# Factorization network: the first block's shifted rows turned on TensorE, and the layers of the first blocks interleaved

**Profile.** The page is one execution under the profiler, slowest core; times in us unless marked ns, Lnnn a source line. Parts: engine busy times, 40 slices in busy tenths (PEclk is TensorE's granted clock), DMA queues, the critical chain, the costliest instruction groups (busy, mean ns, idle before and its releaser), DMA issues.

```text
span 2613.6 us, 32227 instructions
## 1 busy us (share of the span) xinstructions
PE 2446.3 (94%) x8112; PEld 1498.9 (57%) x8112; DVE 2256.6 (86%) x2478; ACT 1755.5 (67%) x2402; POOL 1970.6 (75%) x1206
## 2 busy tenths in 40 slices
PE   0599999999999999999999999999999999999999
PEld 0365565656556565655656565565656556566643
DVE  0499989989888998989899998989999898999961
ACT  1477777767767776777677676767767676776731
POOL 6678788787878878787887877788787778855630
PEclk9899999999999999999999999999999999999999
DMA  2644453444445344444544443444445344444400
GB/s 61 164 114 123 113 139 108 129 111 130 107 112 138 106 127 115 126 111 119 132 112 124 112 135 101 120 131 113 124 112 136 100 122 129 113 122 115 123 34 1
DMA packets 195438, 298.23 MB, mean 114 GB/s; under 512 B 41342, under 2 KB 55934, under 8 KB 195196
## 3 DMA queue, kind: packets, MB, share of 16 engines
q1 hardware_dynamic: 175364, 292.16, 40.2%
q0 software_dynamic: 19968, 5.15, 2.4%
q10 hardware_dynamic: 8, 0.01, 0.0%
HBM read 287.33 MB, written 9.84 MB: 114 GB/s over the span
## 4 chain that ended last, share of the span: by engine, by line
POOL 50%; issue 22%; DVE 12%; PE 7%; ACT 5%; SPq 2%; DMA 1%; DVEq 0%; POOLq 0%; ACTq 0%
POOL p_lo L433 33%; POOL emb L422 17%; DVE prod L702 7%; PE acc L828 4%; ACT p_hi L538 3%; DVE prod L682 2%; ACT hid L508 2%; DVE d_lo L713 2%; PE acc L883 1%; DVE stage L708 1%; SPq L355 1%; DMA x_copy<-x_scratch 1%; PE hid L874 1%; PE hid L872 1%; SPq L338 1%
## 5 line engine op out<-in xcount | busy, mean ns | idle before, releaser
L433 POOL TENSOR_TENSOR p_lo<-prod,p_hi 128x1024 fp32r<-128x1024 f32 x576 | 1372.7, 2389 | 392.4 <-ACT p_hi L538 386.6
L702 DVE TENSOR_TENSOR prod<-hid,x_copy 128x1024 f32<-128x1024 f32 x1024 | 1227.3, 1214 | 120.2 <-POOL p_lo L433 65.2
L828 PE MATMUL acc<-prod,w_sb 128*128 128x512 f32 (+1 forms) x2688 | 1230.8, 594 | 0.1
L538 ACT ACTIVATE p_hi<-prod 128x1024 fp32r<-128x1024 f32 x576 | 608.2, 1056 | 266.0 <-DVE prod L702 261.0
L828 PEld LDWEIGHTS acc<-prod,w_sb 128*128 128x128 f32 (+1 forms) x2688 | 505.5, 190 | 465.7 <-issue 428.0
L508 ACT ACTIVATE hid<-acc,b_sb 32x512 f32<-32x512 f32 x1024 | 659.7, 644 | 136.9 <-DVE prod L702 112.0
L422 POOL DMA_INDIRECT emb<-tbl_in,ids_tile x624 | 597.1, 957 | 155.0 <-issue 129.1
L828 PE MATMUL acc<-p_hi,w_hi 128*128 128x512 f32 x1152 | 554.7, 481 | 0.8 <-ACT p_hi L538 0.8
L546 ACT ACTIVATE d_hi<-stage 128x512 fp32r<-128x512 f32 x512 | 305.6, 597 | 292.5 <-DVE stage L708 284.6
L828 PE MATMUL acc<-p_hi,w_lo 128*128 128x512 f32 x1152 | 451.5, 392 | 0.0
L828 PE MATMUL acc<-p_lo,w_hi 128*128 128x512 f32 x1152 | 367.9, 400 | 69.2 <-POOL p_lo L433 67.9
(11 more groups left out here) (34 smaller groups left out, 705.0 us busy)
## 6 DMA issues: line engine op xcount, KB each, us to landing
x_copy<-x_scratch SPq DMA_DIRECT2D x1280, 128.0 KB, 3.0
x_shift<-x_scratch SPq DMA_DIRECT2D x448, 234.0 KB
emb<-tbl_in,ids_tile POOLq DMA_INDIRECT x624
x_scratch<-x_t SPq DMA_DIRECT2D x64, 78.0 KB
x_scratch<-x_t SPq DMA_DIRECT2D x64, 40.0 KB
z_scratch<-z SPq DMA_DIRECT2D x32, 64.0 KB
x_copy<-w_split_in SPq DMA_DIRECT2D x1, 1664.0 KB
x_copy<-z_scratch SPq DMA_DIRECT2D x2, 768.0 KB, 5.4
```

What stands on the lines that cost most here:

```text
L433: nc.gpsimd.tensor_tensor(p_lo[:, at, :, :], prod[:, pos, :, :], p_hi[:, at, :, :].bitcast(F32), ALU.subtract).then_inc(lo_ready, 1)
L538: nc.scalar.activation(p_hi[:, index % P_RING, :, :], prod[:, pos, :, :], ACT.Copy).then_inc(hi_ready, 1)
L702: nc.vector.tensor_tensor(prod[:, slot, :, :], left.unsqueeze(1).to_broadcast([P, PAIR, COLS]), x_copy[:, r % XC, pair * PAIR:(pair + 1) * ...
L828: return nc.tensor.matmul(bank, w, rhs, start=first, stop=last)
```

**Old kernel.**

| what | value |
| --- | --- |
| device time, median of 3 runs | 2614.64 us (2614.57 to 2616.45) |
| profiled execution, span | 2613.6 us |
| TensorE busy | 2446.3 us, 94% |
| VectorE busy | 2256.6 us, 86% |
| GpSimd busy | 1970.6 us, 75% |
| ScalarE busy | 1755.5 us, 67% |

**Computes.**

```python
def layers(x, W0, W1, W2, b0, b1, b2):      # x: (2048, 39, 16), the gathered rows
    h, outs = x, []
    for i, S in enumerate([128, 128, 128]):
        Wr = Ws[i].reshape(39, h.shape[1], S)
        out = jax.nn.relu(jnp.einsum('bfd,bgd,fgs->bsd', x, h, Wr) + bs[i][None, :, None])
        if i != n_layers - 1:
            h, direct = (out[:, :S // 2], out[:, S // 2:])
        else:
            direct = out
        outs.append(direct)
    return jnp.sum(jnp.concatenate(outs, axis=1), axis=-1)
e = jnp.stack([tbl_0[ids[:, 0]], ..., tbl_38[ids[:, 38]]], axis=1)
z = layers(e, W0, W1, W2, b0, b1, b2)
h = jnp.concatenate([z, dense_ctx], axis=1)
h = jnp.maximum(h @ W_top1 + b_top1, 0.0)
h = jnp.maximum(h @ W_top2 + b_top2, 0.0)
y = h @ W_top3
```

**Modification.** Block 0's shifted rows no longer come through the scratch. Three ScalarE and three VectorE copies lay out its four dimensions wrapped round (`wrapped`, in the room of `direct01`), TensorE transposes seven windows of four dimensions into the banks of `hid`, and ScalarE copies each pair of windows into the N slots of `prod` (`x_first`), where VectorE reads them. ScalarE spreads dimensions 0 to 3 first, and the other twelve after the first pair of windows; only that second copy frees `emb` for the second tile's gathers. SyncE writes block 0's rows, loads its wide copies, and then writes and loads block 1's shifted rows. Layer 0 of blocks 1 and 2 (products, transposes of blocks 2 and 3, contraction) goes after slot 6 of layer 1 of blocks 0 and 1. The second tile's gathers are spread 18 ahead of the steps, 6 in the first step (one after each low part from the third) and 15 in the second (two after each low part from the second). From the third step on the order is that of before.

```diff
 GATHERS = (12, 12, 11, 4)
-FIRST_GATHERS = 31
+EARLY_GATHERS = (18, 6, 15)
...
 FIRST_AFTER = (5, 6, 8, 9)
+EARLY_FIRST_AFTER = 6
+EARLY_READ1_AFTER = (3, 5, 5)
+EARLY_READ0_AFTER = (3, 5, 5)
+EARLY_SUM01_AFTER = 3
+EARLY_EMB_AFTER = 7
+WRAP = FIELDS + (K0 - 1) * DELTAS
 assert all(KINDS[1][i] != "D" for i in (*READ0_AFTER, READ2_AFTER, READ_X_AFTER, SUM01_AFTER))
 assert all(KINDS[2][i] != "D" for i in (*READ1_AFTER, READ2_AFTER, EMB_AFTER, *FIRST_AFTER))
...
         w_staged = x_copy[:, 1, :, :].rearrange("p k c -> p (k c)")[:, 0:len(SPLIT_W) * PAIR * LAYER]
+        x_first = prod[0:ROWS0, SLOTS[0]:SLOTS[0] + N_RING, :, :]
         b_sb = sb("b_sb", [P, 3])
         direct01 = sb("direct01", [P, 2, COLS])
+        emb_wrap = direct01[:, :, :].rearrange("p a n -> p (a n)")[:, 0:DB * WRAP * DELTAS]
+        wrapped = emb_wrap.rearrange("p (d f j) -> p d f j", d=DB, j=DELTAS)
         direct2 = sb("direct2", [P, COLS])
         part01 = sb("part01", [P, BPT, P])
         part2 = sb("part2", [P, BPT, P])
...
-            def load_shift(m, r):
+            def write_x(m, r):
                 slot = r % SCR
                 sp.wait_ge(x_t_ready, m + 1)
...
-                if r >= 1:
+
+            def load_shift(m, r):
+
+                slot = r % SCR
+                if r >= 2:
                     wait_multiplied(sp, 0, m - 1, SLOTS[0] - 1)
                 for k in range(K0):
...
             load_ids(1)
-            load_shift(0, 0)
+            write_x(0, 0)
+            load_copies(0, 0)
+            write_x(1, 1)
             load_shift(1, 1)
-            load_copies(0, 0)
             def step(n, r, t):
                 if r % BPT == 2 and r < BLOCKS - 2 * BPT:
                     load_ids(t + 2)
+                if r == 0:
+                    load_copies(1, 1)
                 if r < BLOCKS - 2:
+                    write_x(n + 2, r + 2)
                     load_shift(n + 2, r + 2)
-                if r < BLOCKS - 1:
+                if 1 <= r < BLOCKS - 1:
                     load_copies(n + 1, r + 1)
                 if r >= BPT and r % BPT == 2:
...
                 if r < 2:
-                    todo = list(range(FIRST_GATHERS + r, FIELDS, 2))
+                    todo = list(range(sum(EARLY_GATHERS[:r + 1]), sum(EARLY_GATHERS[:r + 2])))
                 elif r < BLOCKS - BPT - 2:
                     f = sum(GATHERS[:(r - 2) % BPT])
                     todo = list(range(f, f + GATHERS[(r - 2) % BPT]))
@@ -452,8 +477,9 @@
                     part_slot(*w)
                     if i == 1 and todo and r % BPT == 2:
                         begin_gathers(t + 2)
-                    if i >= 2 and todo:
-                        gather(todo.pop(0))
+                    for _ in range((2 if i >= 1 else 0) if r == 1 else (1 if i >= 2 else 0)):
+                        if todo:
+                            gather(todo.pop(0))
                 for f in todo:
...
             begin_gathers(1)
-            for f in range(FIRST_GATHERS):
+            for f in range(EARLY_GATHERS[0]):
                 gather(f)
...
             act.wait_ge(w_loaded, 16 * 5)
             nc.scalar.activation(w_hi[:, :, :, :].rearrange("p a b c -> p (a b c)"), w_staged,
                                  ACT.Copy).then_inc(w_rounded, 1)
-            copy_emb(0)
+            act.wait_ge(gathered, 16 * FIELDS)
+            by_dim = emb[:, :].rearrange("p (f d) -> p d f", d=DIM)
+            rep = emb_rep[:, :, :].rearrange("p d (f j) -> p d f j", j=DELTAS)
+
+            def copy_dims(lo, hi):
+                src = by_dim[:, lo:hi, :].unsqueeze(3).to_broadcast([P, hi - lo, FIELDS, DELTAS])
+                return nc.scalar.activation(rep[:, lo:hi, :, :], src, ACT.Copy)
+
+            copy_dims(0, DB).then_inc(first_emb_copied, 1)
+            for j in range(DELTAS):
+                nc.scalar.activation(wrapped[:, :, 0:FIELDS - j, j], by_dim[:, 0:DB, j:FIELDS],
+                                     ACT.Copy).then_inc(emb_wrapped, 1)
             read_x(0, 0)
+            for i in range(SLOTS[0]):
+                n = min(PAIR, K0 - i * PAIR)
+                act.wait_ge(shift_turned, i + 1)
+                nc.scalar.activation(x_first[:, i, 0:n, :], turned_at(i)[0:ROWS0, 0:n, :],
+                                     ACT.Copy).then_inc(first_shift_ready, 1)
+                if i == 0:
+                    copy_dims(DB, DIM).then_inc(emb_copied, 1)
             read_x(1, 1)
             read_hidden(0, 0, 0, 0)
             read_hidden(0, 0, 0, 1)
             read_direct(0, 0, 0)
+            def read_group(layer, m, r, part):
+                if part < NG:
+                    read_hidden(layer, m, r, part)
+                else:
+                    read_direct(layer, m, r)
+
+            def early_step(n, r):
+                def after_slot_of_layer1(i):
+                    if i == SLOTS[1] - 1:
+                        read_x(n + 2, r + 2)
+                    if r == 0 and i == SLOTS[1] - 1:
+                        read_group(0, 1, 1, 0)
+                        read_group(0, 1, 1, 1)
+                        read_group(0, 1, 1, 2)
+                    for part in range(NG + 1):
+                        if r == 1 and i == EARLY_READ1_AFTER[part]:
+                            read_group(1, 0, 0, part)
+
+                def after_slot_of_layer2(i):
+                    for part in range(NG + 1):
+                        if i == EARLY_READ0_AFTER[part]:
+                            read_group(0, 2, 2, part)
+                        if i == READ1_AFTER[part]:
+                            read_group(1, 1, 1, part)
+                    if i == EARLY_EMB_AFTER:
+                        copy_emb(1)
+
+                round_layer(1, n, r, after_slot_of_layer1)
+                if r == 1:
+                    round_layer(2, 0, 0, after_slot_of_layer2)
+
             def step(n, r, t):
                 def after_slot_of_layer1(i):
-                    if i == READ2_AFTER and r >= 2:
+                    if i == READ2_AFTER:
                         read_direct(2, n - 2, r - 2)
                     if i == READ_X_AFTER and r < BLOCKS - 2:
                         read_x(n + 2, r + 2)
                     for part in range(NG + 1):
                         if i == READ0_AFTER[part] and r < BLOCKS - 1:
-                            if part < NG:
-                                read_hidden(0, n + 1, r + 1, part)
-                            else:
-                                read_direct(0, n + 1, r + 1)
+                            read_group(0, n + 1, r + 1, part)
                 def after_slot_of_layer2(i):
                     if i == EMB_AFTER and r % BPT == 1 and r < BLOCKS - BPT:
                         copy_emb(t + 1)
                     for part in range(NG + 1):
                         if i == READ1_AFTER[part]:
...
-                            if part < NG:
-                                read_hidden(1, n, r, part)
-                            else:
-                                read_direct(1, n, r)
+                            read_group(1, n, r, part)
                 round_layer(1, n, r, after_slot_of_layer1)
-                if r >= 1:
-                    round_layer(2, n - 1, r - 1, after_slot_of_layer2)
-                else:
-                    for i in range(SLOTS[2]):
-                        after_slot_of_layer2(i)
-
-            for r in range(BPT):
+                round_layer(2, n - 1, r - 1, after_slot_of_layer2)
+
+            for r in range(2):
+                early_step(r, r)
+            for r in range(2, BPT):
                 step(r, r, 0)
             with act.Fori(1, TILES - 1) as t:
                 for j in range(BPT):
...
@@ -673,16 +740,21 @@
             def products0(m, r, i):
+                k, n = i * PAIR, min(PAIR, K0 - i * PAIR)
+                if r == 0:
+                    dve.wait_ge(first_shift_ready, i + 1)
+                    shift = x_first[:, i, 0:n, :]
+                else:
+                    if i == 0:
+                        dve.wait_ge(shift_loaded, m * (16 * K0))
+                    dve.wait_ge(first_used, m * SLOTS[0] + (i + 1 - SLOTS[0]))
+                    shift = x_shift[0:ROWS0, k:k + n, :]
                 if i == 0:
-                    dve.wait_ge(shift_loaded, (m + 1) * (16 * K0))
                     dve.wait_ge(transposed, m + 1)
-                if r >= 1:
-                    dve.wait_ge(first_used, m * SLOTS[0] + (i + 1 - SLOTS[0]))
-                k, n = i * PAIR, min(PAIR, K0 - i * PAIR)
                 nc.vector.tensor_tensor(
                     prod[0:ROWS0, i, 0:n, :],
                     x_rep[:, :].unsqueeze(1).to_broadcast([ROWS0, n, COLS]),
-                    x_shift[0:ROWS0, k:k + n, :], ALU.mult).then_inc(first_ready, 1)
+                    shift, ALU.mult).then_inc(first_ready, 1)
             def products(layer, m, r, after_slot):
@@ -746,18 +818,27 @@
...
                         dve.wait_ge(z_written, t * 32)
```

(60 more changed lines are left out.)

**Estimate beforehand.** The prediction took the running kernel to be bound by TensorE, with the change acting in the start-up. Its terms, 10 + 5 - 3, gave 12 us (13 by GpSimd's row): 2602 us, 8 times in 10 between 2593 and 2609.

**After the run.** Run time went down by 0.89%.

The changed kernel takes 2592.94 us (median of 4 runs, 2592.34 to 2593.18), against 2615.55 us for the kernel before in the same comparison. The ratio is 0.9911, with a 95% interval from 0.9897 to 0.9925: 22.6 us less, where 12 to 13 were forecast.

What follows compares the result with a forecast made beforehand.

Steps and rivals of the forecast that it cites:

- after that the loop is unchanged and keeps the lead: Loop after the start-up: its work and cost stay as before, so the 12 to 13 us won earlier remain.
- The term of the start-up: Start-up before the third block, TensorE mostly idle: 10 + 5 - 3 is 12 us won, 13 by GpSimd's row.
- The early part: Block 0's start: contraction at about 66 us instead of 78.1, first low part 13 us earlier, block 1's layer 0 about 97.
- 10 us for seven slots of block 0's layer 1 done by 97 us: TensorE in start-up: seven of ten slots, about 10 us, already done when block 1's layer 0 runs at about 97 us.
- the 28 added transposes: TensorE in start-up: turning block 0's shifted rows costs about 8 us, at four in 1.18 us, in otherwise idle time.
- The 5 us pause before 125.7 us, for block 2's shifted rows, goes too: TensorE in start-up: its pause waiting for block 2's shifted rows disappears, 5 us won.
- 15 gathers put two by two between low parts: Second step, GpSimd: these gathers were charged as a loss of 2 to 4 us.
- The way to the other side: Second step: gathers, nine low parts and next tile's copy make GpSimd last, TensorE loses the lead, 2620 us; slower 0.04.

**Why the prediction had the way right and the size wrong.**

**The main cause of the gain was not in the forecast.** About 20 of the 22.6 us come from the place of VectorE's loop in its instruction stream, which the change moved by four instructions, and not from what the change does. The kernel before, with four instructions that do nothing put ahead of that loop, took 2594.93 instead of 2614.81 us. The changed kernel, with 124 such instructions, which put the top of the loop 128 instructions behind where the kernel before has it, took 2612.97 instead of 2592.94 us. That the change moved the loop the right way was luck: the forecast had the sign right, and left out most of the gain.

**How the stall worked.** In the kernel before, VectorE's sequencer waited twice in a row at each of 13 returns to the top of the loop: 3.5 to 4.0 us for the loop's first instruction and, after that one instruction, 3.5 to 4.5 us for the next. In the changed kernel the same two distances are 0.3 and 0.1 us. A packet of 8,192 bytes comes in each of the two waits (at 535.3 and 539.8 us in one pass), and none of the changed kernel's returns has one. That VectorE waited for the packets is read from this. By the author's estimate of 128 instructions to a packet, the loop's first instruction was the last one of its packet in the kernel before. The first wait was hidden by products already queued, which ran until 538.0 us in that pass; the second was not: VectorE stood still 13 times, for 49.3 us in all. Of a stall of 3.8 us on average some 1.6 reached TensorE (20.2 us more lead over 13 returns). TensorE had work queued: over the stall at 538 us it stayed busy without a pause until 565.1 us. Part of the rest may have reached it later, as waits for GpSimd's low parts (83 such waits with 67.9 us in the whole kernel before, 70 with 62.2 us in the changed one). In the changed kernel with 100 added instructions the packets came in every pass (86 on the instruction queue against 20), and the first wait at the 13 returns was 3.6 to 3.9 us. But the second distance was 0.1 us, there was no stall at a return, and the time was 2593.8 us.

**The step that failed: "after that the loop is unchanged and keeps the lead".** The loop's instructions are unchanged, its cost is not. The sign to see it by was in the profile of before: 13 waits of up to 4.1 us for "issue" in VectorE's list of waits, as many as the loop has returns. The forecast has no term for them. It took the loop's cost as fixed because the change leaves the loop's instructions alone.

**The term of the start-up was mis-sized: 12 to 13 us forecast, 2 to 3 measured.** The lead, the time by which TensorE transposes the same block earlier than in the kernel before, is 2.3 us when the loop begins. In whole times it is 3.2 us with the stalls in both kernels (2612.97 against 2616.22 us) and 2.0 us with the stalls in neither (2592.94 against 2594.93 us). The early part came as forecast: block 0's contraction at 64.4 us (66 forecast), the first low part at 85.8 us (86), block 1's layer 0 at 98.8 us (97). The forecast then added three terms, and TensorE's busy time shows what became of each:
- 10 us for seven slots of block 0's layer 1 done by 97 us. Until 98 us TensorE is busy for 24.7 us instead of 10.6, and 5.3 of the 14.1 us more are the 28 added transposes (8 forecast). That leaves 8.8 us, about as forecast.
- 5 us more for the pause before 125.7 us: "The 5 us pause before 125.7 us, for block 2's shifted rows, goes too". The pause went, and a longer one came. Layer 1 of block 1 now follows layer 1 of block 0 on TensorE with no other group between them, and both use the same one of the two accumulator banks, so TensorE stood idle for 9.9 us until ScalarE had read block 0's layer 1. From 98 to 133 us it is busy for 25.1 us instead of 30.0: 4.9 us lost where 5 were to be won. This is the step of the start-up that failed. Behind the idle time the granted clock was 0.50 between 121 and 125 us, and a matmul `acc<-p_hi,w_lo` took 0.63 us there against 0.39 us from 127.6 us on; the kernel before has a stretch at 0.50 too, between 90 and 98 us.
- 2 to 4 us less for "15 gathers put two by two between low parts". From 133 to 167 us TensorE is busy for 1.0 us less. What the gathers alone cost is not shown. They lie beside the wait for the bank: with ScalarE's reads moved earlier, TensorE started 2.7 us earlier and then waited 3.7 us for low parts (2593.55 us). With the gathers begun two low parts later, it waited for the bank as before, and the second tile's copy came 5.7 us later (2598.37 us).

Together 8.8 less 4.9 less 1.0 is 2.9 us, near the 2.3 us of lead at block 6; the count is rough, since the same matmul is busy for 0.63 us at the clock of 0.50 and for 0.39 us at 1.00. VectorE's wait of 9.4 us for block 3's shifted rows is no further loss: the products behind it begin at 148.1 us, and began at 151.9 us in the kernel before. What both edits together, or a third accumulator bank, would give was not tried.

**The way to the other side** (GpSimd last, 2620 us) didn't come: in the changed kernel the second tile's copy started at 159.1 us, and block 4's transposes at 162.6 us, before the 166.3 us of the kernel before. The run with the later gathers shows that this margin is thin: there the copy started at 164.8 us, block 4's transposes waited for it until 166.6 us, and the kernel took 5.4 us more than the changed one.

**What to carry to other kernels.**

Before costing a change ahead of a loop, look in the profile of before for waits on "issue" whose number is that of the loop's returns, and for instruction packets that come back in every pass: an edit ahead of the loop can remove them, as two added instructions did here for 19.7 us, or bring them in, as 124 did in the changed kernel for 20.0 us. When a change is timed, follow one repeated instruction through both traces and see where the lead grows. A few satisfied waits ahead of the loop are a cheap control: they tell what the edit does from what its length does. And before counting a pause as won, ask which wait stands behind it: here it was the read of the accumulator bank.

**What the runs showed of the hardware.**

- A loop's place alone was worth 20 us of 2615 (0.8%): 2614.81 us with 186 recorded instructions ahead of VectorE's loop, 2595.12 us with 188, 2594.93 us with 190.
- The instruction queue's packets in the loop's passes were of 8,192 bytes, and two loops with 186 and 314 recorded instructions ahead of them, 128 apart, stalled alike: 13 times for 49.3 us, and 13 times among 14 waits of 56.0 us.
- For a loop of 318 instructions, five packets came in a pass with 186, 290 and 314 recorded instructions ahead of the loop, and none from the second return to the 13th with 188 and 190. Later packets of a pass came 130 (186 ahead) and 128 and 126 recorded instructions apart (290 ahead); about 128 instructions to a packet is the author's estimate from these.
- From the branch to the sequencer's next record it took 3.5 to 4.0 us in the kernel before, with a packet in between, and 0.3 us in the changed one, with none. The record after that came 3.5 to 4.5 us later with 186 ahead and 4.2 to 4.5 us with 314, with a packet in between, and 0.1 us later with 290. VectorE's queued products hid the one wait of 3.6 to 3.9 us with 290 ahead; of the two with 186 they left 2.8 to 4.1 us of standstill.
